# Top 32 of two heads by pairwise comparison on TensorE and ScalarE instead of VectorE passes

**Profile.** How to read it: one execution, slowest core, us unless ns; L and a number is a source line. 1 busy time by engine, 2 the same in 40 slices (tenths; PEclk the granted TensorE clock), 3 DMA queues, 4 the chain that set the end, 5 groups by cost and what they waited for, 6 DMA issues and landing times.

```text
span 622.0 us, 11266 instructions
## 1 busy us (share of the span) xinstructions
PE 435.0 (70%) x2638; PEld 347.4 (56%) x2641; DVE 463.7 (75%) x2474; ACT 328.7 (53%) x895; POOL 361.8 (58%) x641
## 2 busy tenths in 40 slices
PE   4444474444456257879899998952999999999900
PEld 2322353232334223335789988851599999999900
DVE  6999999999999945996766876776056665655626
ACT  4233554444433538882567764532267777777600
POOL 6756677666985443526532254557357777777630
PEclk9999995555555559997899996995899999999965
DMA  9930010000000000000992000000122222222139
GB/s 222 257 96 17 18 31 22 17 18 17 18 18 2 1 0 2 1 1 1 328 380 81 18 18 18 19 19 10 36 54 70 71 69 73 74 77 69 53 103 336
DMA packets 52625, 42.50 MB, mean 68 GB/s; under 512 B 29288, under 2 KB 47376, under 8 KB 52176
## 3 DMA queue, kind: packets, MB, share of 16 engines
q1 hardware_dynamic: 45664, 29.40, 16.3%
q0 software_dynamic: 4768, 10.28, 5.2%
q10 hardware_dynamic: 2128, 2.10, 1.1%
HBM read 32.07 MB, written 9.70 MB: 67 GB/s over the span
## 4 chain that ended last, share of the span: by engine, by line
PE 19%; DVE 19%; POOL 9%; issue 7%; ACT 4%; DVEq 3%; DMA 2%; SPq 0%; POOLq 0%; ACTq 0%
PE bank L679 16%; POOL rsx L664 4%; DVE wT L1827 3%; DVE o_t L1816 3%; POOL slot_table L641 2%; DVE st L1840 2%; DVEq L1814 2%; PE bank L935 2%; DMA WR<-result 2%; ACT R L1191 2%; DVE tmp L1835 1%; POOL rsx L663 1%; DVE mvx L1841 1%; DVE hmax L1573 1%; POOL rs L478 1%
## 5 line engine op out<-in xcount | busy, mean ns | idle before, releaser
L679 PE MATMUL bank<-K,xT 128*128 128x256 f32 x64 | 32.2, 657 | 67.2 <-ACT xT L1067 67.2
L679 PEld LDWEIGHTS bank<-xT,EPB 128*128 128x128 f32 x624 | 75.6, 192 | 3.5 <-issue 1.5
L679 PE MATMUL bank<-xT,EPB 128*128 128x128 f32 x624 | 76.1, 275 | 1.1 <-ACT xT L1287 1.1
L1364 DVE MATCH_REPLACE8 EPB<-top,EPB 128x64 f32<-128x64 f32 x384 | 75.6, 208 | 0.0
L679 PE MATMUL bank<-R,K 128*128 x312 | 73.6, 379 | 0.0
L679 PE MATMUL bank<-V,EPB 128*128 128x34 f32 (+1 forms) x384 | 62.2, 327 | 11.6 <-ACT EPB L1087 11.6
L679 PEld LDWEIGHTS bank<-V,EPB 128*128 128x128 f32 x384 | 59.2, 240 | 17.8 <-ACT EPB L1087 17.8
L477 POOL TENSOR_SCALAR rs<-mv 128x1 f32<-128x1 f32 (+1 forms) x68 | 15.3, 225 | 85.9 <-DVE mv L1405 39.2
L679 PEld LDWEIGHTS bank<-K,xT 128*128 128x128 f32 x64 | 18.3, 315 | 76.2 <-ACT xT L1067 73.5
L679 PEld LDWEIGHTS bank<-R,K 128*128 128x128 f32 x312 | 56.3, 190 | 6.1
L1347 DVE MAX8 top<-EPB 128x8 f32<-128x64 f32 x384 | 54.7, 208 | 0.0
(11 more groups left out here) (252 smaller groups left out, 1211.3 us busy)
## 6 DMA issues: line engine op xcount, KB each, us to landing
WR<-in_fside_Bx8xSxS_dram SPq DMA_DIRECT2D x16, 256.0 KB, 2.9
WR<-in_L_ffn_w_dram SPq DMA_DIRECT2D x2, 2048.0 KB, 12.4
R<-in_L_ffn_w_dram SPq DMA_DIRECT2D x2, 2048.0 KB, 21.1
X<-in_x_dram SPq DMA_DIRECT2D x4, 512.0 KB, 4.9
tokens<-XN SPq DMA_DIRECT2D x16, 128.0 KB
WR<-result SPq DMA_DIRECT2D x3, 512.0 KB, 8.2
WR<-result ACTq DMA_DIRECT2D x3, 512.0 KB, 8.8
out_dram<-X SPq DMA_DIRECT2D x3, 512.0 KB, 6.3
```

Of the source, the lines that this page charges most:

```text
L679: return nc.tensor.matmul(out, lhsT, rhs, start=start, stop=stop)
L1364: last = V.match_replace(w0[:, t % 2, h * S2:(h + 1) * S2], top8[:, r % 2, h], src[:, h * S2:(h + 1) * S2], LOWEST)
```

**Starting point.**

| what | value |
|---|---|
| median time | 626.59 us |
| profiled execution, and its span | 624.12 us, 622.0 us |
| 0 to 217 us: VectorE, TensorE, ScalarE, GpSimd busy | 210.65, 103.12, 95.67, 147.70 us |
| 120 to 140 us: VectorE, TensorE busy; granted clock | 20.00, 9.76 us; 0.50 |
| ScalarE ACTIVATE of 128x1024 in another stage, mean | 1078 ns |
| eight exponentials of one tile (their records) | 138.22 to 140.67 us |

**Reference program.**

```
qh, kh, vh = heads(layernorm(x)), heads(ctx), heads(ctx)       # 8 heads of 32
probs = softmax(einsum('bhqd,bhkd->bhqk', qh, kh))             # 64 keys
rank = argsort(argsort(-attention_weight, -1), -1)             # [2, 8, 1024, 64]; ties: lower index first
probs = probs * (rank < 32)
probs = probs / (sum(probs) + 1e-5)
out = layernorm(einsum('bhqk,bhkd->bhqd', probs, vh)) * gamma + beta
x = x + tanh(g_xattn[0]) * out
# then: fake-quantised gated FFN, a masked attention with 16 heads, a top-2 mixture of 8 experts
```

**Patch.** From the sixth tile on, heads 6 and 7 leave the VectorE passes. For the eleven tiles, in groups of four, four and three, the side input of the two heads is split into three bfloat16 terms (GpSimd `remainders`), transposed by TensorE and copied out by ScalarE as `terms`. A group takes 16 steps of four key shifts each (48 steps, four per iteration from 2 to 13). In a step TensorE forms the differences of all pairs at that shift in one pair of banks (PD), ScalarE writes their signs, and TensorE adds them up in bank 7. The sums are copied, transposed back (`winner`), and GpSimd keeps keys with a positive one. Scores and values lose their second bank. Constants for the comparisons are made at the start, and several semaphores are merged.

```diff
+        PD = stack.enter_context(nc.psum_tensor("bank34", [P, 1024], F32))
+        PS += [PD[:, 0:512], PD[:, 512:1024]]
...
+    RANKED = ((5, 9), (9, 13), (13, 16))
+    UNIT_IT = 2
...
@@ GpSimd
-                link(nc.gpsimd.tensor_scalar(p0[:, u], w0[:, u], LOWEST, None, ALU.is_equal))
+                if t < RK0:
+                    link(nc.gpsimd.tensor_scalar(p0[:, u], w0[:, u], LOWEST, None, ALU.is_equal))
+                else:
+                    g = RANK_GROUP[t]
+                    pool.wait_ge(rank_ready, DONE[f"l{g}"])
+                    nc.gpsimd.tensor_scalar(p0[:, u, HD * S2:], winner[:, g % 2, t - RANKED[g][0]], 0.0, None, ALU.is_gt)
+                    link(nc.gpsimd.tensor_scalar(p0[:, u, 0:HD * S2], w0[:, u, 0:HD * S2], LOWEST, None, ALU.is_equal))
...
+                link(nc.gpsimd.tensor_tensor(r, a, high(a), ALU.subtract))
+                nc.gpsimd.tensor_tensor(low[:, i:i + t1 - t0], r, high(r), ALU.subtract).then_inc(rem_ready, 1)
@@ TensorE
-                if t >= 2:
-                    pe.wait_ge(exp0, t - 1)
-                    pe.wait_ge(nmax0, t - 1)
+                if t >= 1:
+                    pe.wait_ge(exp0, t)
+                    pe.wait_ge(nmax0, t)
                 for c in range(DC):
-                    last = matmul(PS[u][:, c * HC0 * S2:(c + 1) * HC0 * S2], xT[:, u, c], K0[:, b, c])
+                    last = matmul(PS[0][:, c * HC0 * S2:(c + 1) * HC0 * S2], xT[:, u, c], K0[:, b, c])
...
+            def rank_step(n):
+
+                if n >= 1:
+                    pe.wait_ge(signed, n)
+                if n < NU_R * len(RANKED):
...
+                    for h in range(2):
+                        matmul(PS[3 + h][:, 0:w], differ[:, j], terms[:, g % 2, h, 0:w], stop=False)
+                    for h in range(2):
+                        rows = slice(h * S2, (h + 1) * S2)
+                        last = matmul(PS[3 + h][:, 0:w], differ[rows, j], terms[rows, g % 2, 2, 0:w], start=False)
+                    last.then_inc(differed, 1)
+                if n >= 1:
...
+                    for h in range(2):
+                        last = matmul(PS[7][h * S2:(h + 1) * S2, 0:w], gather[:, j], signs[:, u, h, 0:w], start=False,
+                                      stop=(j == NU_R - 1))
...
             for it in range(NT + 1):
                 if it + 1 < NT:
-                    queries0(it + 1)
+                    x_transpose(it + 1)
...
+                if unit_of(it, 1) is not None:
+                    rank_step(unit_of(it, 1))
+                if it in WL_AT:
+                    pe.wait_ge(xT_ready, it + 2)
+                    winner_transpose(WL_AT.index(it))
...                                   # transposes of p0, values, terms, weights
+                for slot in (2, 3):
+                    if unit_of(it, slot) is not None:
+                        rank_step(unit_of(it, slot))
+                if it + 1 < NT:
+                    queries0(it + 1)
+                if unit_of(it, 4) is not None:
+                    rank_step(unit_of(it, 4))
@@ ScalarE
+            def sign_unit(it, slot):
...
+                act.wait_ge(differed, n + 1)
+                nc.scalar.activation(signs[:, n % 2, :, 0:w], PD[:].rearrange("p (h n) -> p h n", h=2)[:, :, 0:w], ACT.Sign,
+                                     bias=tie[:, n % NU_R:n % NU_R + 1]).then_inc(signed, 1)
...
                 if it + 1 < NT:
                     evac_x(it + 1)
+                sign_unit(it, 0)
...                                   # p0T, terms, weights, the next tile's norm
+                sign_unit(it, 1)
                 t = it - 3
                 if 0 <= t < NT:
                     act.wait_ge(rs1_ready, t + 1)
                     normalise(XN[:, t], X[:, t], 2, t).then_inc(xn1_ready, 1)
+                sign_unit(it, 2)
...                                   # the eight exponentials of tile it
+                sign_unit(it, 3)
@@ VectorE
-            HALF = H0 // 2
+            def half_heads(t, half):
+                n = (H0 if t < RK0 else HD) // 2
+                return range(half * n, (half + 1) * n)
...
-                for h in range(half * HALF, (half + 1) * HALF):
+                for h in half_heads(t, half):
```

More of the change, by code:

```diff
@@ L19 @@
 MASKED = -1e30
+TINY = 1.1754943508222875e-38
 ROUND = 12582912.0
@@ L61, in flamingo_kernel @@
     NXT, NY = 5, 3
+    HD = 6
+    RANKED = ((5, 9), (9, 13), (13, 16))
+    RK0, NU_R = RANKED[0][0], 16
+    UNIT_IT = 2
+    WL_AT = [UNIT_IT + 4 * (g + 1) for g in range(len(RANKED))]
+    TT_AT = {2: 9, 3: 10, 4: 11, 5: 12, 7: 13, 8: 14, 9: 15}
+    REM_AT = {it - 1: t for it, t in TT_AT.items()}
+    EVENTS = ["d0", "d1", "s", "t0"] + [t for it, t in TT_AT.items() if it < WL_AT[0]] + ["w0", "l0"]
+    EVENTS += [t for it, t in TT_AT.items() if it > WL_AT[0]] + ["w1", "l1", "w2", "l2"]
+    RANK_GROUP = {t: g for g, (t0, t1) in enumerate(RANKED) for t in range(t0, t1)}
+    EVAC_IT = {t: it for it, t in TT_AT.items()} | {f"l{g}": it for g, it in enumerate(WL_AT)}
+    DONE = {name: i + 1 for i, name in enumerate(EVENTS)}
     KEEP_X, KEEP_H, KEEP_E = (7, 8), (12, 20), 40
@@ L84, in sem @@
             return stack.enter_context(nc.semaphore(name))
-        PS = [stack.enter_context(nc.psum_tensor(f"bank{i}", [P, 512], F32)) for i in range(8)]
+        PS = [stack.enter_context(nc.psum_tensor(f"bank{i}", [P, 512], F32)) for i in range(3)]
+        PD = stack.enter_context(nc.psum_tensor("bank34", [P, 1024], F32))
+        PS += [PD[:, 0:512], PD[:, 512:1024]]
+        PS += [stack.enter_context(nc.psum_tensor(f"bank{i}", [P, 512], F32)) for i in range(5, 8)]
         X = sb("X", [P, NT, D])
@@ L194, in flamingo_kernel @@
         dq = R[:, 6144:6144 + 768].bitcast(BF16).rearrange("p (c i) -> p c i", c=DC)
+        awp = R[:, 6912:8320].rearrange("p (t n) -> p t n", n=P)
+        rem = R[:, 8320:8832].rearrange("p (t n) -> p t n", n=P)
+        low = R[:, 8832:9088].bitcast(BF16).rearrange("p (t n) -> p t n", n=P)
+        band = R[:, 9088:9152].bitcast(BF16)
+        nband = R[:, 9152:9216].bitcast(BF16)
+        terms = R[:, 9216:10752].bitcast(BF16).rearrange("p (u j n) -> p u j n", u=2, j=3)
+        signs = R[:, 10752:11776].bitcast(BF16).rearrange("p (u h n) -> p u h n", u=2, h=2)
+        winner = R[:, 11776:12288].bitcast(BF16).rearrange("p (u t n) -> p u t n", u=2, n=P)
+        winT = R[:, 12288:12544].bitcast(BF16)
+        tie = R[:, 12544:12560]
+        zero_b = R[:, 12560:12561].bitcast(BF16)[:, 0:1]
+        differ = R[:, 12800:13824].bitcast(BF16).rearrange("p (j n) -> p j n", n=P)
+        gather = R[:, 13824:14336].bitcast(BF16).rearrange("p (j k) -> p j k", k=S2)
         hid = R[:, 0:NU * 512].rearrange("p (k n) -> p k n", k=NU)
@@ L240, in flamingo_kernel @@
         ld_aw = [sem(f"ld_aw{i}") for i in range(3)]
+        ld_awp = [sem(f"ld_awp{i}") for i in range(2)]
+        rem_ready = sem("rem_ready")
+        rank_tr = sem("rank_tr")
+        rank_ready = sem("rank_ready")
+        differed = sem("differed")
+        signed = sem("signed")
         ld_wattn = sem("ld_wattn")
@@ L369, in flamingo_kernel, with high @@
         block = stack.enter_context(nc.Block())
+        def high(a):
+            return a.bitcast(BF16).rearrange("p t (n two) -> p t n two", two=2)[:, :, :, 1]
         x_tiles = x.rearrange("b (t p) d -> p (b t) d", p=P)
@@ L386, in load_aw, with load_ranked @@
                 b, tb = t // TB, t % TB
-                sp.dma_start(aw[:, t % 3].rearrange("p (h k) -> p h k", h=H0),
-                             fside[b, :, tb * P:(tb + 1) * P, :].rearrange("h p k -> p h k")).then_inc(ld_aw[t % 3], 16)
+                n = H0 if t < RK0 else HD
+                sp.dma_start(aw[:, t % 3].rearrange("p (h k) -> p h k", h=H0)[:, 0:n],
+                             fside[b, 0:n, tb * P:(tb + 1) * P, :].rearrange("h p k -> p h k")).then_inc(ld_aw[t % 3], 16)
+            def load_ranked(t):
+                b, tb = t // TB, t % TB
+                sp.dma_start(awp[:, t - RK0].rearrange("p (h k) -> p h k", h=2),
+                             fside[b, HD:H0, tb * P:(tb + 1) * P, :].rearrange("h p k -> p h k")).then_inc(
+                                 ld_awp[0 if t < RANKED[0][1] else 1], 16)
             def load_x(g):
@@ L403, in _ @@
             load_aw(2)
+            for t in range(*RANKED[0]):
+                load_ranked(t)
             for dst, src in ((graw[:, 0:2], g_xattn), (graw[:, 2:4], g_ffn), (craw[:, 0:1], clip_x),
@@ L411, in _ @@
             sp.dma_start(mask_i[:], mask.rearrange("b (t p) k -> p (b t) k", p=P)).then_inc(ld_mask, 16)
+            for t in range(RANKED[0][1], NT):
+                load_ranked(t)
             for i, w in enumerate((wq, wk, wv, wo)):
@@ L478, in rstd @@
                 link(nc.gpsimd.tensor_tensor(r, r, minus_half[:, 0:t1 - t0], ALU.pow))
-                link(nc.gpsimd.tensor_tensor(nb[:, which, t0:t1], m[:, :, 0], r, ALU.mult))
```

(173 more changed lines are left out.)

86 lines of the change are left out of this document (47 added, 39 removed).

**Predicted.** It took a loop from GpSimd's mask to the exponentials, 14.7 us a turn at full clock against VectorE's 13.9, to bound the first attention; +10, +3 and -5 us gave +8, so 634 us; it expected 633, range 602 to 660.

**Effect.** The kernel now needs 12.2% more time.

The kernel takes 701.16 us after the change (median of four runs, 698.69 to 702.37) against 626.57 us before in the same runs: 1.1224 times as long, 95% interval 1.1169 to 1.1278. That is 74.6 us more, and the first attention holds it.

A forecast was written before the change was run, and what follows sets the result against it.

The forecast's parts named there:

- this second loop: First attention: from GpSimd's mask to the last exponential, 11.5 us before the change, lengthened by Signs and steps to 14.7 us.
- The forecast saving of 28 us: VectorE in the first attention: two heads fewer in eleven tiles, at 1.27 us per head, remove 28 us.
- The strongest way named to the other side: Comparison steps hide behind GpSimd's masking, VectorE keeps the pace and gains the full 28 us: 599 us; no separate chance.
- the clock: First attention: denser TensorE gets the full clock for most of the stage, taking some 1.7 us off the old products.
- The loop's turn at full clock: First attention, mask to exponentials: 11.5 - 1.7 + 3 + 2.5 less 0.6 = 14.7 us, against 13.9.
- Its two large terms: Added to each loop turn: 3 us for Signs with the difference between, 2.5 us for steps before the p0 transposes.
- over 17 us: First attention: length of one loop turn if TensorE stays at half clock.
- the 634 of the sum: Whole kernel at full clock: +10 us in tiles three to fourteen, +3 rounding, -5 last two tiles; +8 us, so 634.
- The base of the sum: First attention, tiles three to fourteen: 14.7 us per turn set against VectorE's 13.9 us per tile, giving +10 us.
- 5 us to gain at 11.5: Last two tiles of the first attention: at 11.5 us they give -5 us.
- the 3 for the rounding: First attention: rounding of weights in three tiles adds 3 us.
- VectorE's 11.4: First attention: VectorE alone could run tiles from the sixth on at about 11.4 us.

**Why the prediction was wrong.**

It forecast 633 us (602 to 660), with a chance of 0.32 for a change within 2% and 0.40 for a loss; measured were 701.16 us, 74.6 us slower.

- **Main cause.** The comparison steps stand in the loop that paces the stage: mask on GpSimd, transposes of p0, copy, values, Signs, exponentials, next mask. With the steps left out and the rest of the change kept, the kernel took 632.91 us, so the steps make 68 us of the 74.6. In a turn of 19.5 us in the trace after the change, the p0 transposes started 3.7 us after p0 was ready, since two steps and the x transposes were ahead of them on TensorE, and a Sign, a difference and a Sign took another 3.8 us before the exponentials.
- **That this second loop would take over from VectorE was right.** VectorE waited about 99 us in the stage, and giving it back all eight heads left the time at 702.81 us. The forecast saving of 28 us was real work removed, but it went into idle time. The strongest way named to the other side, the steps hidden behind GpSimd's masking, did not occur.
- **The step that failed first: the clock.** The prediction took it that a denser TensorE gets the full clock for most of the stage. It was granted 0.64 on the mean from 40 to 250 us, although TensorE was busy 136.6 of the 210 us. It waits for a Sign in each step, and its busy time came in bursts: the six products of a step took 1.26 us in some and 2.05 to 2.14 us in others. With idle products put into those waits the grant was 0.93 and the time 668.50 us: this assumption was worth 33 us, net of what the idle products cost. The Trainium skill ("TensorE: Matmul & The Clock Gate", Part 1) says that "the default state is throttled, and activity releases the throttle"; the filled run agrees with its direction, 0.64 to 0.93.
- **The loop's turn at full clock was right.** It was put at 14.7 us. With the idle products, the seven turns that held neither a group's end nor rounding nor the start took 13.4 to 15.6 us, 14.7 on the mean. Its two large terms held too: 2.2 us ahead of the p0 transposes (2.5 forecast) and 3.2 us for the Signs and the difference (3 forecast). At half clock the prediction had said "over 17 us"; 18.3 and 19.5 us were measured in two turns of the kernel with the change.
- **What the sum left out around it.** With idle products the kernel still took 668.50 us, some 34 us over the 634 of the sum; its last exponentials started 49.3 us later than before the change, where the sum had 8. Three kinds of turn hold most of that. The three that also round weights took 18.9, 21.7 and 22.0 us, the last with a group's end in it, against 17.2, 13.1 and 9.5 before: 23 us, where 3 were allowed. The other two with a group's end, where the mask waits until the sums have been copied, transposed and copied again, took 20.8 and 14.2 us against 13.9 and 11.0: 10 us; the mask waited 17.0, 10.2 and 6.0 us at the three ends. The first two turns took 23.3 and 16.7 us against 17.2 and 11.9: 11 us. What in these turns costs how much was read from the traces and not run apart.
- **The base of the sum was a local one.** It compared 14.7 with 13.9 us, read around 130 us. In the trace before, the twelve turns from 29.66 to 191.09 us averaged 13.5, and the last two took 11.0 and 10.8, so there were no 5 us to gain at 11.5. By these turns the same sum gives about 19 us instead of 8: 12 x 1.25, the 3 for the rounding, and 1 for the last two.
- **What the prediction left out.** Even without comparison steps the kernel was 8 us slower than before (632.91 against 625.04), with 28 us less for VectorE. This is one run, and the runs of the kernel before lie up to 8 us apart, but its trace shows the stage 15.1 us longer (last exponentials at 228.04 against 212.96). Its first turn took 22.7 us against 17.2: TensorE waited 5.7 us there for a weight whose load stood behind eleven new loads of the side input, and ScalarE's copy of it stands ahead of the exponentials. Its later turns were 11.9 to 12.5 us, not VectorE's 11.4, and two group ends took 15.4 and 17.2 us. These are read from that trace and were not run apart.
- **How the 68 us divide.** Bare hand-overs, with products and Signs of 64 columns, cost 19 us (632.91 to 651.92); full Signs on top cost 23 (to 674.77). In the three kernels compared for this, four score products took 2.04 to 2.05 us in all tiles from the third on but one, so TensorE's level was the same. Full products on top of both cost the last 26 us (to 701.16), net of the clock, whose mean grant rose from 0.50 to 0.64 with them. In the other order the shares differ (short Signs first give back 41 us, short products after them 8), so only the first two prices are clean.

**What to carry to other kernels.**

Work moved off a saturated engine is worth only the distance to the next loop: write that loop's turn out (here 11.5 us against 13.9) and add every moved instruction that stands in its order, waits in front of it included, before counting the saving. Then price the turns that are not like the others: the first, the last, those at a group's end and those with other work in them (together the larger part of what the sum missed at full clock). Two engines that take turns on one pair of banks put both their times and two hand-overs into each step (the hand-overs alone were 19 us here). A TensorE busy for two thirds of the time ran mostly at half clock here: price such a loop at half clock unless a row shows the full one under the same bursts.
